# Gaps of 64 bytes between weight chunks in SBUF, and a residual added in place, in a LoRA + mixture-of-experts kernel on one core

## The chip, the cores and the metric

The kernel runs on one core of one Trainium2 chip. The metric is the device time of one execution in microseconds; the median of the runs shown stands for a version.

## The reference

Eight items (B = 8) of 256 tokens with 256 channels pass through two residual layers. Reduced to what matters:

```python
# layer 0: linear layer with a mixture of LoRA adapters (E = 8, R = 16)
out  = einsum('btc,oc->bto', x, W_base) + b_base
lora = einsum('bter,eor,be->bto', einsum('btc,erc->bter', x, As), Bs, cond_8)
x = x + (out + lora * 2.0)
# layer 1: two experts of eight for each item, and a shared expert (H = 256, I = 1024)
w, sel = top_k(softmax(cond_8), 2); w = w / w.sum(-1)
mlp(x, g, u, d) = (gelu(x @ g) * (x @ u)) @ d
x = x + sum_over_selected(w_e * mlp(x, skill_e)) + mlp(x, shared)
```

Everything is float32. The kernel keeps that precision on TensorE by splitting each operand into a high part (rounded to the fp32r type) and a low part (the remainder), and it makes each product out of three matmuls: low weights by high data, high weights by low data, high weights by high data.

## The kernel before, in words

The data lie transposed: channels on the 128 partitions, tokens along the free dimension. The program works on four pairs of items (`PAIRS` = 4, loop variable `it`), and an item's activations are two tiles of 128 channels by 256 tokens.

A pair is worked off in 24 steps, of three in a group: one shared step and two routed steps, and this eight times (`KINDS`). Shared step j uses chunk j of the shared expert (128 of its 1024 hidden units: 3072 bytes per partition for gate, up and down weights), on both items at once, so its matmuls stream 512 columns. Routed step n uses one quarter of one selected expert of one item (two chunks, 6144 bytes per partition), and its matmuls stream 256 columns. `gate_up(it, s)` makes the gate and up products of step s, and `down(it, s - LAG)` with `LAG` = 2 makes the down products of the step two before. A shared step has 18 matmuls (12 for gate and up, 6 for down), a routed step has 36 (24 and 12). On TensorE the order in a group is therefore: gate and up of the shared step, down of a routed step, gate and up of a routed step, down of a routed step, gate and up of a routed step, down of the shared step.

The shared weights are split once, in the first pair, and stay in `s_hi` and `s_lo` (8 chunks each). The expert quarters pass through `w_raw` (4 buffers, filled by DMA) into `w_hi` and `w_lo`, each with `SPLIT` = 4 slots; quarter n lies in slot n % 4. ScalarE writes the high part, VectorE the low part, two routed steps ahead. ScalarE makes GELU, VectorE the product `hid`, and these are split into `hid_hi` and `hid_lo` (three buffers of 2048 bytes). Layer 0 of the next pair is fitted between the steps of the present one: `lora` (12 matmuls of 256 columns, weights `a_hi`/`a_lo`, data `mixed_b_hi`/`mixed_b_lo`) after step 6, `layer0` (24 matmuls of 256 columns, weights `w0_hi`/`w0_lo`, data `x_hi`/`x_lo`) after step 11, and VectorE makes `x1` of the next pair in steps 13 and 14 (`x1_make`). `x1`, `x1_hi` and `x1_lo` each have two halves, used in turn by even and odd pairs.

At the end of a pair VectorE adds `x1` to the two PSUM accumulators `out_ps0` and `out_ps1` (`residual`, done in step 1 of the next pair) and writes the tile `y`; SyncE stores `y` to HBM (`store_y`, issued before the seventh quarter load of the next pair).

**Where tiles lie.** The program allots the SBUF tiles one behind the other in the order of their `sb(...)` lines, each rounded up to a multiple of 32 bytes. So distances between tiles follow from the sizes alone. What is used below is the distance in bytes per partition from the streamed data to the weights, taken modulo 512. In the kernel before all weight parts that a matmul takes begin at multiples of 512 bytes within `s_hi`, `s_lo`, `w_hi` and `w_lo`, and these four tiles are multiples of 512 long; the data parts begin at multiples of 1024 within `x1_hi` and `x1_lo` or `hid_hi` and `hid_lo`. From `x1_hi` to `s_hi` there are 21312 bytes, 320 modulo 512; `hid_offset`, an unused tile of 48 words, puts `hid_hi` at the same place modulo 512 as `x1_hi`. So every matmul of the 24 steps has its weights at 320 modulo 512 from its data. For `lora` the distance from `mixed_b_hi` to `a_hi` is 0 modulo 512, and for `layer0` that from `x_hi` to `w0_hi` is 352.

The order of work is written out by hand for each engine; semaphores tie the engines together. The functions that the diff touches follow.

Of the kernel before, what the change touches and what calls it, by code (L numbers as in the profile page):

```python
# [6 lines left out]
def cond_resid_kernel(nc, x, small, base_wT, experts, shared, outT, B, E):  # L7
# [15 lines left out]
    F32, F32R, BF16, U32 = mybir.dt.float32, mybir.dt.float32r, mybir.dt.bfloat16, mybir.dt.uint32  # L23
    ALU, ACT, AX = mybir.AluOpType, mybir.ActivationFunctionType, mybir.AxisListType

    P = 128
    H, T = x.shape[0] // B, x.shape[1]
    KH = H // P
    ITEMS = 2
    PT = ITEMS * T  # L30
    IC = KH * T
    PAIRS = B // ITEMS
    CHUNKS = shared.shape[0] // P
    CW = shared.shape[1]
    QUARTERS = experts.shape[0] // (E * P)
    QC = CHUNKS // QUARTERS
    QW = QC * CW
# [10 lines left out]
    assert small.shape == (P, B_AT + H) and PT == 512 and QC * T == PT and CW == 3 * H  # L48

    LAG = 2  # L50
    HB = 3
    RAW = 4
    SPLIT = 4
# [9 lines left out]
    def earlier(it):  # L63

        return not isinstance(it, int) or it >= 1
# [6 lines left out]
    with ctx:  # L72
        def sb(name, shape, dt=F32):
            return ctx.enter_context(nc.sbuf_tensor(name, shape, dt))
# [16 lines left out]
        x1 = sb("x1", [P, 2 * ITEMS * IC])  # L91
# [9 lines left out]
        idle = sb("idle", [P, T], BF16)  # L101

        s_raw = sb("s_raw", [P, CW])
        s_hi, s_lo = sb("s_hi", [P, CHUNKS, CW], F32R), sb("s_lo", [P, CHUNKS, CW], F32R)
        w_raw = sb("w_raw", [P, RAW, QW])
        w_hi, w_lo = sb("w_hi", [P, SPLIT, QW], F32R), sb("w_lo", [P, SPLIT, QW], F32R)
        gelu = sb("gelu", [P, 2, PT])
        hid = sb("hid", [P, 2, PT])
        sb("hid_offset", [P, 48])
        hid_hi, hid_lo = sb("hid_hi", [P, HB, PT], F32R), sb("hid_lo", [P, HB, PT], F32R)  # L110
        y = sb("y", [P, KH, PT])

        def bank(name):
            return ctx.enter_context(nc.psum_tensor(name, [P, PT], F32))
# [3 lines left out]
        out_ps = [bank(f"out_ps{m}") for m in range(KH)]  # L118
# [31 lines left out]
        y_done = sem("y_done")  # L150
# [16 lines left out]
        def x1_pair(tile, it, k):  # L167

            v = tile[:].rearrange("p (n t) -> p n t", t=T)
            start = parity(it) * (ITEMS * KH) + k  # L170
            if isinstance(start, int):
                return v[:, start:start + (ITEMS - 1) * KH + 1:KH, :]
            return v[:, bass.DynSlice(start, ITEMS, KH), :]

        def cols(start, n):
            return slice(start, start + n) if isinstance(start, int) else bass.ds(start, n)
# [4 lines left out]
        @block.sync  # L181
        def _(sp):
            numbers = top_e[:].rearrange("p b n -> p (b n)")

            def load_x(it):
                if earlier(it):

                    sp.wait_ge(x1_done, it * ITEMS)
                sp.dma_start(x_in[:].rearrange("p (n t) -> p n t", t=T),
                             x_v[:, cols(it * (ITEMS * KH), ITEMS * KH), :]).then_inc(x_loaded, 16)  # L190

            def load_shared(j):
                if j >= 1:
                    sp.wait_ge(s_lo_done, j)
                sp.dma_start(s_raw[:], shared[j * P:(j + 1) * P, :]).then_inc(s_loaded, 16)

            def store_y(it):
                for m in range(KH):
                    sp.wait_ge(y_done, it * KH + (m + 1))
                    sp.dma_start(outT_v[:, m, cols(it * PT, PT)], y[:, m, :]).then_inc(y_stored[m], 16)  # L200

            def load_pair(it, first=False, last=False):
                for r in range(ROUTED):
                    if r == RAW + AHEAD and not first:

                        store_y(it - 1)
                    if r == RAW and not last:
                        load_x(it + 1)
                    item, choice = r // (2 * QUARTERS), r // QUARTERS % 2
                    if r % QUARTERS == 0:  # L210
                        if first:
                            sp.wait_ge(chosen, ITEMS if r == 0 else B)
                        e = sp.value_load(numbers[0:1, cols(it * (ITEMS * TOP) + item * TOP + choice, 1)],
                                          min_val=0, max_val=E - 1)
                        row = sp.snap(e * (QUARTERS * P))
                    if not first or r >= RAW:

                        sp.wait_ge(w_lo_done, it * ROUTED + (r - RAW + 1))
                    sp.dma_start(w_raw[:, r % RAW, :], experts[bass.ds(row + (r % QUARTERS) * P, P), :]) \
                      .then_inc(w_loaded[r % RAW], 16)  # L220
                    if first and r % PER_S == PER_S - 1 and 1 + r // PER_S < CHUNKS:
                        load_shared(1 + r // PER_S)

            sp.dma_start(small_in[:], small).then_inc(small_loaded, 16)
            load_x(0)
            sp.dma_start(base[:].rearrange("p (k n) -> p k n", k=KH), base_wT.rearrange("(k p) n -> p k n", p=P)) \
              .then_inc(base_loaded, 16)
            load_shared(0)
            load_pair(0, first=True)
            with sp.Fori(1, PAIRS - 1) as it:  # L230
                load_pair(it)
            load_pair(PAIRS - 1, last=True)
            store_y(PAIRS - 1)
            for m in range(KH):
                sp.wait_ge(y_stored[m], 16 * PAIRS)


        @block.gpsimd
        def _(pool):
            nc.gpsimd.memset(table[:], 0.0).then_inc(table_set, 1)  # L240
            nc.gpsimd.memset(idle[:], 0.0).then_inc(idle_set, 1)
            for i in range(ITEMS):
                pool.wait_ge(x_hi_done, i + 1)
                c = slice(i * IC, (i + 1) * IC)
                nc.gpsimd.tensor_tensor(x_lo[:, c], x_in[:, c], x_hi[:, c].bitcast(F32), ALU.subtract) \
                  .then_inc(x_lo_done, 1)
            pool.wait_ge(s_hi_done, 1)
            nc.gpsimd.tensor_tensor(s_lo[:, 0, :], s_raw[:], s_hi[:, 0, :].bitcast(F32), ALU.subtract) \
              .then_inc(s_lo_done, 1)


# [1 line left out]
        def _(act):  # L253
# [24 lines left out]

            def shared_part(j):
                act.wait_ge(s_loaded, 16 * (j + 1))  # L280
                nc.scalar.activation(s_hi[:, j, :], s_raw[:], ACT.Copy).then_inc(s_hi_done, 1)

            def quarter_part(it, r, known_free=False):
                act.wait_ge(w_loaded[r % RAW], it * (16 * ROUTED // RAW) + 16 * (r // RAW + 1))

                if r >= SPLIT:
                    act.wait_ge(down_done, it * STEPS + (step_of(r - SPLIT) + 1))
                elif not known_free:
                    act.wait_ge(down_done, it * STEPS + (step_of(r - SPLIT + ROUTED) + 1 - STEPS))
                nc.scalar.activation(w_hi[:, r % SPLIT, :], w_raw[:, r % RAW, :], ACT.Copy).then_inc(w_hi_done, 1)  # L290

            def pair(it, first=False, last=False):
                for s, (is_shared, n) in enumerate(KINDS):
# [52 lines left out]
        def _(dve):  # L346
# [40 lines left out]
            def lo_part(out, value, hi):  # L387
                return nc.vector.tensor_tensor(out, value, hi.bitcast(F32), ALU.subtract)  # L388
# [28 lines left out]
            def x1_make(it, i):  # L417

                dve.wait_ge(l0_ready, it * ITEMS + (i + 1))
                for m in range(KH):  # L420
                    ins = nc.vector.scalar_tensor_tensor(  # L421
                        x1_chunk(x1, it, i, m), l0_ps[i][:, m * T:(m + 1) * T], bias[:, m:m + 1],
                        x_in[:, i * IC + m * T:i * IC + (m + 1) * T], ALU.add, ALU.add)
                ins.then_inc(x1_done, 1)
# [4 lines left out]

            def shared_part(j):  # L430
                dve.wait_ge(s_hi_done, j + 1)
                lo_part(s_lo[:, j, :], s_raw[:], s_hi[:, j, :]).then_inc(s_lo_done, 1)

            def quarter_part(it, r):
                dve.wait_ge(w_hi_done, it * ROUTED + (r + 1))
                lo_part(w_lo[:, r % SPLIT, :], w_raw[:, r % RAW, :], w_hi[:, r % SPLIT, :]).then_inc(w_lo_done, 1)

            def residual(it, m):

                if m < KH - 1:  # L440
                    dve.wait_ge(out_ready, it * (KH - 1) + (m + 1))
                else:
                    dve.wait_ge(down_done, it * STEPS + STEPS)
                if earlier(it):
                    dve.wait_ge(y_stored[m], 16 * it)
                nc.vector.tensor_tensor(y[:, m, :].rearrange("p (i t) -> p i t", t=T),
                                        out_ps[m][:].rearrange("p (i t) -> p i t", t=T), x1_pair(x1, it, m),
                                        ALU.add).then_inc(y_done, 1)

            def pair(it, first=False, last=False):  # L450
                for s, (is_shared, n) in enumerate(KINDS):
# [255 lines left out]
```

## Time and profile before

| quantity | value |
|---|---|
| median of 2 runs | 431.96 us (431.71 to 432.21) |
| profiled execution | 431.95 us, of which the span from first to last instruction is 430.1 us |
| TensorE busy | 419.7 us (98%), 3054 matmuls |
| TensorE weight loads | 392.3 us (91%), 3054 |
| VectorE, ScalarE | 282.4 us (66%), 230.0 us (53%) |
| granted TensorE clock | 0.996 of full speed |
| HBM | 56.14 MB read, 2.10 MB written |

Matmuls are pipelined: one is recorded from its issue until its result is there, so consecutive matmuls overlap in the record. The time that a matmul costs in a stream is the distance between the starts of two that follow each other, here called the pace. The 1.85 us between the span and the time of the execution lie outside of the instructions.

### The profile page before, as it was taken

Reading aid. Unit: us, or ns where it says so; the run is one execution under the profiler, and the core shown is the slowest. Engines: PE = TensorE matmul, PEld = TensorE weight load, DVE = VectorE, ACT = ScalarE, POOL = GpSimd, SP = SyncE. Lnnn points to the kernel's source line nnn. Section 1 sums busy time; section 2 is a strip of 40 time slices with the busy share of each in tenths; the row PEclk is TensorE's granted clock in tenths of the full one; section 3 lists DMA queues with packets and bytes.
Section 4 is the critical chain, followed back from the end, with each engine's and each line's share of the span. In section 5 each row is a group of like instructions: output and inputs, shape, how many; then the busy total and the mean of one; then the engine's idle time right before and its main releaser. Section 6 shows DMA issues by size and latency. Waiting matters only on the chain.

```text
span 430.1 us, 8037 instructions
## 1 busy us (share of the span) xinstructions
PE 419.7 (98%) x3054; PEld 392.3 (91%) x3054; DVE 282.4 (66%) x369; ACT 230.0 (53%) x302; POOL 4.9 (1%) x9
## 2 busy tenths in 40 slices
PE   5899999999999999999999999999999999999996
PEld 4899999999999999999999999999999999999995
DVE  5799584886567577466667847568565666665643
ACT  5677463575556455365455745356545545555441
POOL 2100000000000000000000000000000000000000
PEclk9899999999999999999999999999999999999999
DMA  4864541373534442134543324423434543232001
GB/s 144 324 232 185 185 183 41 143 289 118 192 127 149 146 148 92 64 140 148 195 146 133 137 77 142 146 73 117 135 113 148 197 147 117 107 143 77 2 0 50
DMA packets 14076, 58.62 MB, mean 136 GB/s; under 512 B 1376, under 2 KB 3680, under 8 KB 14048
## 3 DMA queue, kind: packets, MB, share of 16 engines
q1 hardware_dynamic: 14048, 58.24, 38.7%
q8 instruction: 19, 0.31, 0.3%
q14 instruction: 9, 0.07, 0.1%
HBM read 56.14 MB, written 2.10 MB: 135 GB/s over the span
## 4 chain that ended last, share of the span: by engine, by line
PE 96%; DVE 1%; DMA 1%; ACT 0%; issue 0%; SPq 0%
PE gate_ps L527 10%; PE out_ps L527 10%; PE up_ps L527 10%; PE gate_ps L528 10%; PE up_ps L528 10%; PE gate_ps L529 10%; PE up_ps L529 10%; PE out_ps L529 10%; PE out_ps L528 10%; PE l_ps L527 1%; PE l_ps L529 1%; PE l_ps L528 1%; DMA x_in<-x 1%; DVE x L421 0%; DVE prob L367 0%; DVE w_lo L388 0%
## 5 line engine op out<-in xcount | busy, mean ns | idle before, releaser
L388 DVE TENSOR_TENSOR w_lo<-w_raw,w_hi 128x1536 fp32r<-128x1536 f32 x64 | 112.2, 1753 | 4.8 <-ACT w_hi L290 4.7
L297 ACT ACTIVATE gelu<-gate_ps 128x512 f32<-128x512 f32 x96 | 57.1, 595 | 98.5 <-PE gate_ps L529 98.5
L290 ACT ACTIVATE w_hi<-w_raw 128x1536 fp32r<-128x1536 f32 x64 | 94.9, 1483 | 0.0
L309 ACT ACTIVATE hid_hi<-hid 128x512 fp32r<-128x512 f32 x96 | 60.6, 631 | 61.7 <-DVE hid L457 42.7
L460 DVE SCALAR_TENSOR_TENSOR hid<-gelu,route_w,up_ps 128x512 f32<-128x512 f32 x64 | 47.7, 745 | 68.4 <-PE up_ps L529 43.7
L388 DVE TENSOR_TENSOR hid_lo<-hid,hid_hi 128x512 fp32r<-128x512 f32 x96 | 65.9, 686 | 19.0 <-ACT hid_hi L309 19.0
L527 PE MATMUL out_ps<-hid_hi,w_lo 128*128 128x256 f32 x256 | 70.9, 277 | 0.0
L529 PE MATMUL gate_ps<-x_hi,w_hi 128*128 128x256 f32 (+1 forms) x256 | 70.8, 277 | 0.0
L529 PE MATMUL up_ps<-x_hi,w_hi 128*128 128x256 f32 (+1 forms) x256 | 70.8, 277 | 0.0
L527 PE MATMUL gate_ps<-x_hi,w_lo 128*128 128x256 f32 (+1 forms) x256 | 70.8, 277 | 0.0
L527 PE MATMUL up_ps<-x_hi,w_lo 128*128 128x256 f32 (+1 forms) x256 | 70.8, 277 | 0.0
L528 PE MATMUL gate_ps<-x_lo,w_hi 128*128 128x256 f32 (+1 forms) x256 | 70.8, 277 | 0.0
L528 PE MATMUL up_ps<-x_lo,w_hi 128*128 128x256 f32 (+1 forms) x256 | 70.8, 277 | 0.0
L528 PE MATMUL out_ps<-hid_lo,w_hi 128*128 128x256 f32 x256 | 70.8, 277 | 0.0
L529 PE MATMUL out_ps<-hid_hi,w_hi 128*128 128x256 f32 x256 | 70.8, 276 | 0.0
L528 PEld LDWEIGHTS out_ps<-hid_lo,w_hi 128*128 128x128 f32 x256 | 48.1, 188 | 1.5
L527 PEld LDWEIGHTS out_ps<-hid_hi,w_lo 128*128 128x128 f32 x256 | 48.1, 188 | 1.4
L527 PEld LDWEIGHTS up_ps<-x_hi,w_lo 128*128 128x128 f32 x256 | 48.2, 188 | 0.0
L527 PEld LDWEIGHTS gate_ps<-x_hi,w_lo 128*128 128x128 f32 x256 | 48.2, 188 | 0.0
L528 PEld LDWEIGHTS up_ps<-x_lo,w_hi 128*128 128x128 f32 x256 | 48.1, 188 | 0.0
L529 PEld LDWEIGHTS gate_ps<-x_hi,w_hi 128*128 128x128 f32 x256 | 48.1, 188 | 0.0
L529 PEld LDWEIGHTS up_ps<-x_hi,w_hi 128*128 128x128 f32 x256 | 48.1, 188 | 0.0
(78 smaller groups left out, 622.4 us busy)
## 6 DMA issues: line engine op xcount, KB each, us to landing
w_raw<-experts SPq DMA_DIRECT2D x64, 768.0 KB, 4.5
s_raw<-shared SPq DMA_DIRECT2D x8, 384.0 KB, 3.1
x_in<-x SPq DMA_DIRECT2D x4, 512.0 KB, 4.8
outT<-y SPq DMA_DIRECT2D x8, 256.0 KB, 2.7
small_in<-small SPq DMA_DIRECT2D x1, 293.0 KB, 2.8
base<-base_wT SPq DMA_DIRECT2D x1, 256.0 KB, 4.8
```

The source lines that it names most:

```text
L290: nc.scalar.activation(w_hi[:, r % SPLIT, :], w_raw[:, r % RAW, :], ACT.Copy).then_inc(w_hi_done, 1)
L297: nc.scalar.activation(gelu[:, s % 2, :], gate_ps[s % 2][:], ACT.Gelu_apprx_tanh) \
L309: nc.scalar.activation(hid_hi[:, s % HB, :], hid[:, s % 2, :], ACT.Copy).then_inc(hid_hi_done, 1)
L388: return nc.vector.tensor_tensor(out, value, hi.bitcast(F32), ALU.subtract)
L460: ins = nc.vector.scalar_tensor_tensor(hid[:, s % 2, :], gelu[:, s % 2, :], w, up_ps[s % 2][:], ALU.mult, ALU.mult)
L527: nc.tensor.matmul(out, wl, xh, start=start, stop=False)
L528: nc.tensor.matmul(out, wh, xl, start=False, stop=False)
L529: return nc.tensor.matmul(out, wh, xh, start=False, stop=stop)
```

## The change

It does two things.

- Behind each chunk of `s_hi` and `s_lo` and behind each slot of `w_hi` and `w_lo` there are now 16 unused words (64 bytes). An unused tile `w_offset` (256 bytes) is put before `w_lo`, and `hid_offset` grows from 192 to 448 bytes; with them the first chunk or slot of each of these tiles, and `hid_hi` and `hid_lo`, lie where they did modulo 512. The reads and writes themselves keep their shapes.
- The residual is added in place in `x1`, the tile `y` is dropped, and the stores read `x1`. `x1_make` of pair `it` now waits, from the third pair on, until the stores of pair `it - 2`, which used the same half of `x1`, are done.

```diff
+    GAP = 16
@@
-        s_hi, s_lo = sb("s_hi", [P, CHUNKS, CW], F32R), sb("s_lo", [P, CHUNKS, CW], F32R)
+        s_hi, s_lo = sb("s_hi", [P, CHUNKS, CW + GAP], F32R), sb("s_lo", [P, CHUNKS, CW + GAP], F32R)
         w_raw = sb("w_raw", [P, RAW, QW])
-        w_hi, w_lo = sb("w_hi", [P, SPLIT, QW], F32R), sb("w_lo", [P, SPLIT, QW], F32R)
+        w_hi = sb("w_hi", [P, SPLIT, QW + GAP], F32R)
+        sb("w_offset", [P, 4 * GAP])
+        w_lo = sb("w_lo", [P, SPLIT, QW + GAP], F32R)
         gelu = sb("gelu", [P, 2, PT])
         hid = sb("hid", [P, 2, PT])
-        sb("hid_offset", [P, 48])
+        sb("hid_offset", [P, 7 * GAP])
         hid_hi, hid_lo = sb("hid_hi", [P, HB, PT], F32R), sb("hid_lo", [P, HB, PT], F32R)
-        y = sb("y", [P, KH, PT])
@@ store_y
-                    sp.dma_start(outT_v[:, m, cols(it * PT, PT)], y[:, m, :]).then_inc(y_stored[m], 16)
+                    sp.dma_start(outT_v[:, m, cols(it * PT, PT)].rearrange("p (i t) -> p i t", t=T), x1_pair(x1, it, m)) \
+                      .then_inc(y_stored[m], 16)
@@ x1_make
                 dve.wait_ge(l0_ready, it * ITEMS + (i + 1))
+                if not isinstance(it, int) or it >= 2:
+                    for m in range(KH):
+                        dve.wait_ge(y_stored[m], 16 * (it - 1))
@@ residual
-                if earlier(it):
-                    dve.wait_ge(y_stored[m], 16 * it)
-                nc.vector.tensor_tensor(y[:, m, :].rearrange("p (i t) -> p i t", t=T),
-                                        out_ps[m][:].rearrange("p (i t) -> p i t", t=T), x1_pair(x1, it, m),
-                                        ALU.add).then_inc(y_done, 1)
+                nc.vector.tensor_tensor(x1_pair(x1, it, m), out_ps[m][:].rearrange("p (i t) -> p i t", t=T),
+                                        x1_pair(x1, it, m), ALU.add).then_inc(y_done, 1)
```

The other lines of the diff take the slices `:CW` and `:QW` where a whole chunk or slot is written.

TensorE, ScalarE and GpSimd keep every row of their order. On VectorE the waits move. This is the residual inside the loop over pairs, before (`y` is the old tile, `x` is `x1`):

```order
127 L445 ISA [waits out_ready]
128 L446 REGISTER_ALU [waits y_stored0]
129 L446 ISA
130 L446 TENSOR_TENSOR y<-out_ps,x 128x512
131 L443 ISA
132 L446 ISA [waits y_stored1,down_done]
133 L446 TENSOR_TENSOR y<-out_ps,x 128x512
```

And the same place after:

```order
127 L450 REGISTER_ALU [waits out_ready]
128 L450 REGISTER_ALU
129 L450 ISA
130 L450 TENSOR_TENSOR x<-out_ps,x 128x2x256
131 L449 ISA
132 L450 ISA [waits down_done]
133 L450 TENSOR_TENSOR x<-out_ps,x 128x2x256
```

The waits for the stores have gone from here. They stand now ahead of `x1_make`, in the same loop, 76 rows further on; this is that place before and then after:

```order
206 L421 REGISTER_ALU [waits l0_ready]
207 L421 ISA
208 L421 SCALAR_TENSOR_TENSOR x<-l_ps,small_in,x_in 128x256
209 L421 ISA
210 L421 SCALAR_TENSOR_TENSOR x<-l_ps,small_in,x_in 128x256
```

```order
206 L427 REGISTER_ALU [waits y_stored1,y_stored0,l0_ready]
207 L427 ISA
208 L427 SCALAR_TENSOR_TENSOR x<-l_ps,small_in,x_in 128x256
209 L427 ISA
210 L427 SCALAR_TENSOR_TENSOR x<-l_ps,small_in,x_in 128x256
```

The number of instructions there is the same; one wait has become three. On SyncE's queue the stores keep their place among the loads, and the first of the two has two register instructions more ahead of it.

## Rows read from the trace of the kernel before

**Rows 1.** Part 1 of the page: busy time, share of the span, instructions

```profile
PE 419.7 (98%) x3054; PEld 392.3 (91%) x3054; DVE 282.4 (66%) x369; ACT 230.0 (53%) x302; POOL 4.9 (1%) x9
```

**Rows 2.** Part 4 of the page: the chain that ended last, by engine

```profile
PE 96%; DVE 1%; DMA 1%; ACT 0%; issue 0%; SPq 0%
```

**Rows 3.** Groups of TensorE instructions: count, busy us, mean ns of one

```profile
L527 PE MATMUL out_ps<-hid_hi,w_lo 128*128 128x256 f32 x256 | 70.9, 277 | 0.0
...
L528 PE MATMUL out_ps<-hid_lo,s_hi 128*128 128x512 f32 x64 | 25.3, 396 | 0.0
...
L528 PEld LDWEIGHTS out_ps<-hid_lo,w_hi 128*128 128x128 f32 x256 | 48.1, 188 | 1.5
```

**Rows 4.** Timeline, second pair: start us, duration us, engine; a load beside a matmul

```profile
150.04 0.28 PE L528 MATMUL up_ps<-x_lo,w_hi 128*128 x1
150.04 0.19 PEld L529 LDWEIGHTS up_ps<-x_hi,w_hi 128*128 128x128 f32 x1
```

**Rows 5.** Timeline of TensorE, second pair, the first matmul of each stretch

```profile
146.36 0.28 PE L527 MATMUL l_ps<-mixed_b_hi,a_lo 128*128 128x256 f32 x1
...
147.80 0.28 PE L527 MATMUL gate_ps<-x_hi,w_lo 128*128 x1
...
154.87 0.40 PE L527 MATMUL out_ps<-hid_hi,s_lo 128*128 128x512 f32 x1
...
159.07 0.28 PE L527 MATMUL out_ps<-hid_hi,w_lo 128*128 128x256 f32 x1
...
160.44 0.28 PE L527 MATMUL gate_ps<-x_hi,w_lo 128*128 x1
...
167.24 0.39 PE L527 MATMUL out_ps<-hid_hi,s_lo 128*128 128x512 f32 x1
...
168.63 0.29 PE L527 MATMUL l_ps<-x_hi,w_lo 128*128 128x256 f32 x1
...
171.48 0.39 PE L527 MATMUL gate_ps<-x_hi,s_lo 128*128 x1
```

**Rows 6.** Two stretches by engine: busy us (count), then granted clock, DMA share, GB/s

```profile
core 0: us, PE busy (x) PEld busy (x) DVE busy (x) ACT busy (x) POOL busy (x), PEclk, DMA share, GB/s
147.80:154.87 7.07, 7.07 (x63) 7.07 (x61) 3.02 (x3) 3.83 (x5) 0.00 (x0) 1.00 0.05 12
159.07:167.24 8.17, 8.17 (x74) 8.17 (x73) 5.89 (x8) 5.63 (x9) 0.00 (x0) 1.00 0.23 89
```

**Rows 7.** Timeline: first stores, `x1_make` of the third pair, end of the program

```profile
126.42 0.97 SPq L200 DMA_DIRECT2D outT<-y  x2
...
181.69 0.87 DVE L421 SCALAR_TENSOR_TENSOR x<-l_ps,small_in,x_in 128x256 f32 x2
...
425.51 1.37 DVE L446 TENSOR_TENSOR y<-out_ps,x 128x512 f32<-128x512 f32 x2 [1.25 <-PE out_ps L529]
...
426.23 1.03 SPq L200 DMA_DIRECT2D outT<-y  x2
```

**Rows 8.** Part 6 of the page: DMA issues, KB each, us to landing

```profile
x_in<-x SPq DMA_DIRECT2D x4, 512.0 KB, 4.8
outT<-y SPq DMA_DIRECT2D x8, 256.0 KB, 2.7
...
base<-base_wT SPq DMA_DIRECT2D x1, 256.0 KB, 4.8
```

More of the change, by code:

```diff
@@ L247, in _ @@
             pool.wait_ge(s_hi_done, 1)
-            nc.gpsimd.tensor_tensor(s_lo[:, 0, :], s_raw[:], s_hi[:, 0, :].bitcast(F32), ALU.subtract) \
+            nc.gpsimd.tensor_tensor(s_lo[:, 0, :CW], s_raw[:], s_hi[:, 0, :CW].bitcast(F32), ALU.subtract) \
               .then_inc(s_lo_done, 1)
@@ L280, in shared_part @@
                 act.wait_ge(s_loaded, 16 * (j + 1))
-                nc.scalar.activation(s_hi[:, j, :], s_raw[:], ACT.Copy).then_inc(s_hi_done, 1)
+                nc.scalar.activation(s_hi[:, j, :CW], s_raw[:], ACT.Copy).then_inc(s_hi_done, 1)
             def quarter_part(it, r, known_free=False):
@@ L289, in quarter_part @@
                     act.wait_ge(down_done, it * STEPS + (step_of(r - SPLIT + ROUTED) + 1 - STEPS))
-                nc.scalar.activation(w_hi[:, r % SPLIT, :], w_raw[:, r % RAW, :], ACT.Copy).then_inc(w_hi_done, 1)
+                nc.scalar.activation(w_hi[:, r % SPLIT, :QW], w_raw[:, r % RAW, :], ACT.Copy).then_inc(w_hi_done, 1)
             def pair(it, first=False, last=False):
@@ L431, in shared_part @@
                 dve.wait_ge(s_hi_done, j + 1)
-                lo_part(s_lo[:, j, :], s_raw[:], s_hi[:, j, :]).then_inc(s_lo_done, 1)
+                lo_part(s_lo[:, j, :CW], s_raw[:], s_hi[:, j, :CW]).then_inc(s_lo_done, 1)
             def quarter_part(it, r):
                 dve.wait_ge(w_hi_done, it * ROUTED + (r + 1))
-                lo_part(w_lo[:, r % SPLIT, :], w_raw[:, r % RAW, :], w_hi[:, r % SPLIT, :]).then_inc(w_lo_done, 1)
+                lo_part(w_lo[:, r % SPLIT, :QW], w_raw[:, r % RAW, :], w_hi[:, r % SPLIT, :QW]).then_inc(w_lo_done, 1)
             def residual(it, m):
```

## The prediction

> **What bounds the kernel now.** I read the busy shares first: TensorE is busy for 419.7 of 430.1 us, VectorE for 66%, ScalarE for 53% [rows 1]. The chain of waits agrees, since 96% of it is TensorE [rows 2]. So the end moves only with the number of matmuls, with their pace, or with the short stretches at start and end. The reader should see in those two views that an engine with a third of its time idle can't be where this change pays or costs.
>
> The next question is what a matmul costs. The groups give 277 ns for one of 256 columns and 396 ns for one of 512 [rows 3], but these are durations with the pipeline's latency in them. The pace comes from the timeline, from the start of one stretch to the start of the next, divided by the number of matmuls between [rows 5]. All matmuls there are of 256 or 512 columns, and TensorE waits for nothing in them:
> - `lora`, 12 of 256 columns, from 146.36 to 147.80: 1.44 us, 120 ns each.
> - the routed stretch behind it (gate and up, down, gate and up, 60 matmuls), from 147.80 to 154.87: 7.07 us, 117.8 ns each.
> - 18 of 512 columns, from 154.87 to 159.07: 4.20 us, 233.3 ns each.
> - the same kinds of 60 routed matmuls, from 160.44 to 167.24: 6.80 us, 113.3 ns each.
> - `layer0`, 24 of 256 columns, from 168.63 to 171.48: 2.85 us, 118.8 ns each.
>
> So there are three paces for the same size, and two of them for the very same lines. The stretches by engine say what doesn't make them [rows 6]: the granted clock is 1.00 in both routed ones, the 2.4 GHz level. VectorE is busy for 3.02 of 7.07 us (43%) and DMA for 0.05 in the slow one, against 5.89 of 8.17 us (72%) and 0.23 in the quick one. Traffic of other engines would make it the other way round. What is left is TensorE's own two streams: the timeline shows the load of the next weights starting at the very moment at which the running matmul starts, 150.04 both [rows 4]. The distance between the addresses of the two streams, modulo 512, is 0 in `lora`, 352 in `layer0`, and 320 in all of the steps. The pace is 120, 118.8 and 113.3, so 320 is the best of the three that the trace has. And a stretch at 0 leaves the routed matmuls behind it at 117.8, until a matmul of 512 columns comes. That is a reading of three places; no row proves that the address is the cause.
>
> **The change part by part.** The trace has 9 groups of 256 routed matmuls like the first of [rows 3], 2304 in all, so 576 for each of the four slots. By the code the shared steps have 576 matmuls less the 12 that the first step does in halves, 564, and 72 for each chunk from 1 to 7.
>
> *Gaps.* They add no instruction. They move the weights: slot n is now at 320 + 64n from its data, so 320, 384, 448 and 0 modulo 512, and chunk j at 320 + 64j, so 320, 384, 448, 0, 64, 128, 192, 256. The data stay. So 1728 of the routed and 504 of the shared matmuls get a distance that they did not have. Only one of these distances stands in the trace, 0, and it is priced by `lora`: 120 - 113.3 = 6.7 ns. The others have bounds alone:
> - for 256 columns at 384 or 448 the nearest rows are `layer0` at 352 (+5.5) and `lora` at 0 (+6.7) above, and nothing lower than the present pace below. I can't exclude a gain, so I take as its bound the same size with the other sign, -6.7. I take 0, the value of the distance 320 that they share most of their path with, and keep both ends.
> - for 512 columns no row has another distance than 320. I scale by columns, 13.4 ns for distance 0, and keep -13.4 to +13.4. One price for a gain does come from rows: two matmuls of 256 columns take 226.6 ns, one of 512 takes 233.3, so 6.7 ns of each 512 is above what the same columns cost otherwise.
>
> The sum in the likeliest case: slot 3 at distance 0, 576 x 6.7 = 3.9 us. Behind it, in the groups with even j, stands the gate and up part of slot 1, 24 matmuls at 117.8 for 113.3, as behind `lora`: 15 such groups x 24 x 4.5 = 1.6 us. (With odd j slot 3 is directly ahead of the 512 columns, and nothing is left over.) Chunk 3: 72 x 13.4 = 1.0 us. Together +6.5 us on TensorE. There is no cover for it: TensorE is the chain.
>
> What the Trainium skill says speaks against any effect. The page "SBUF — State Buffer", section "SBUF: two separate sides", says that PE, ACT and DVE's own port pair never wait on anyone, and "TensorE: Matmul & The Clock Gate", section "Step-by-step: what each phase is for", says that loading the next tile's weights doesn't take read bandwidth from the running matmul because the two have read ports of their own. By these the pace can't hang on a distance and the sum would be 432.0 us; the trace does show the same lines at 117.8 and 113.3 ns at one clock, which the rule leaves without a cause.
>
> *Slices.* ScalarE and VectorE write a chunk or slot of the same size at another start; nothing is added. Should a write take longer, it has 28% of VectorE's time as cover in the quick routed stretch [rows 6]. 0.
>
> *Residual in place.* The same two VectorE instructions, which read PSUM and `x1` as before and write `x1` instead of `y`. They stand in step 1 of the next pair, with VectorE off the chain; only the last two are on it. From 425.51 the two last for 1.37 us [rows 7], and I expect the same for a write in two pieces. Between 0 and +0.1, taken 0.
>
> *The moved wait.* Queued behind it on VectorE are `x1_make`, `x1_lo`, then `hid` of the next step, for which TensorE waits. It asks for stores that are long done: those of the first pair were issued at 126.42 and land 2.7 us later [rows 7, 8], and `x1_make` of the third pair, the first that waits for them, starts at 181.69. That leaves 52 us. The price is two more waits already met, four times at most: 0. If the cover were gone, the first to be late would be `hid` of the next step, which TensorE takes two steps on, some 8 us at 4.2 us a step (18 x 233.3 ns); what is later than that would count in full.
>
> *The stores.* They now move pieces of 1 KB instead of 2 KB. The one that counts is the last, issued in the piece from 426.23. Landing takes 2.7 us with 2 KB pieces; `base` is 256 KB in 1 KB pieces and takes 4.8 us, but it is queued behind the 512 KB of `x_in` [rows 8]. So 0 to +2.1, and I take +0.2, near to the first, since the last store has no load ahead of it. The two register instructions on SyncE are within that.
>
> Sum against the profiled execution of 431.95 us, which is the median of 431.96 but for 0.01: 431.95 + 6.5 + 0.2 = **438.6 us**, slower by 1.5%. About 2%, 8.6 us, is what a measurement of this kernel can tell from no change, so this counts as the same.
>
> **The rivals.**
>
> *B, addresses don't matter*, and the three paces come from something else, such as the order of instructions ahead of a stretch, which the change keeps. For it speaks that the same lines at the same distance have two paces. Against it, that `lora` and `layer0` are the ones that are slow from their first matmul on. 432.0 to 432.5 us.
>
> *C, every distance but 320 is as bad as the two others in the trace.* Low end: 1728 routed at +4.5 = 7.8 us, nothing in the shared steps, 439.9. High end: 1728 x 6.7 = 11.6, slot 0's gate and up behind slot 2, 384 x 4.5 = 1.7, and 504 x 13.4 = 6.8, together 20.1, 452.2. If the pattern repeats after 128 bytes, half of the slots and chunks are at a bad place: 1152 x 6.7 + 288 x 13.4 = 11.6, 443.7. I take 444. For it speaks that two of two other distances are slower.
>
> *D, faster: 320 is itself a bad place, above all for 512 columns.* TensorE reads two streams; with all chunks at one distance they meet in the same way 564 times, at 233.3 ns against the 226.6 of two halves. With eight distances only one chunk keeps that. Its price is 504 x 6.7 = 3.4 us from the shared steps alone, 428.8; it decides in the shared steps as soon as the mean over the chunks is below 233.3 and the routed pace doesn't rise by a quarter of that. The low end has the routed slots 1 to 3 better by 6.7 and the chunks by 13.4: 11.6 + 6.8 = 18.4 us, 413.8. I take 425. Against it speaks that no row shows a pace under 113.3 over a stretch.
>
> The Trainium skill has a floor for this side, in "TensorE: Matmul & The Clock Gate", section "Back-to-back issue gap": N/2.4 + 2.5 ns for an isolated gap, 109.2 for 256 columns and 215.8 for 512. An estimate from that page alone is 2304 x 4.1 + 564 x 17.5 = 19.3 us, 412.7, which the rows neither reach nor exclude.
>
> **How the numbers follow.** The forecast A has 0.30, B 0.20, C 0.22, D 0.28. A's own range is 435 to 441. The range that should hold 8 in 10 reaches from D's middle to C's upper half: 421 to 448 us, which leaves out about 0.1 below and 0.06 above. Faster by over 2% is under 423.3 us: more than half of D, 0.16. Slower by over 2% is over 440.6: nearly all of C and the edge of A, 0.26. The rest, 0.58, is within 2%.
>
> **What would show each step.** In the profile of the changed kernel, the start-to-start pace of the routed stretches, slot by slot: A has slot 3 at 120, slots 0 and 2 at 113.3, and slot 1 behind slot 3 at 117.8; B has 113.3 everywhere but behind `lora`; C has 118 to 120 in slots 1 to 3. The pace of the shared steps chunk by chunk: A has only chunk 3 above 233.3, D has most of them below. `lora` and `layer0` should keep 120 and 118.8, as their tiles don't move. VectorE shouldn't wait for a store ahead of `x1_make`, and the last store should land within 3 us. What would make the prediction wrong: the effect isn't periodic in 512 bytes; the state of the two streams when a stretch begins counts for more than the distance; or the pace of 512 columns reacts to the distance in another measure than that of 256.

## The result and the profile after

| | before | after |
|---|---|---|
| time of the execution | 431.96 us (431.71 to 432.21, 2 runs) | 439.9 us (437.73 to 442.07, 2 runs) |
| ratio after to before | | 1.0174, 95% interval 1.0105 to 1.0243 |
| profiled execution, span | 431.95 us, 430.1 us | 442.07 us, 438.5 us |

The change makes the kernel slower by 1.7%. The forecast was 438.6 us.

First the page of the changed kernel: its busy shares, which answer to [rows 1], and its granted clock in 40 slices of the span.

```profile
PE 428.1 (98%) x3054; PEld 402.0 (92%) x3054; DVE 283.0 (65%) x369; ACT 230.0 (52%) x302; POOL 4.9 (1%) x9
...
PEclk9799999999999999999999999999999999999999
```

TensorE has the same 3054 matmuls and is 8.4 us longer busy, and the span is 8.4 us longer; the busy times of the other engines moved by 0.6 us at most. About 1 us of it isn't the change's: the second slice has a clock of 0.7, and the stretch from TensorE's first matmul to the first gate product took 16.6 us for 15.6. This start took between 13.6 and 16.7 us in the profiled executions of all the kernels below, so a single execution can differ by up to 3 us there. The clock goes with it: in the kernel before it is 15.6 us with a granted clock of 0.84 from 11 to 22 us, and 13.6 us with 1.00 in one whose `lora` and `layer0` lie as before (all at 192, below).

The execution also spent 3.6 us outside the span for 1.85; the other run of the changed kernel has a clock of 0.999, a span of 435.7 us and 2.0 us outside, and one run of the kernel before has 3.9 us outside. From the first gate product to the last matmul it is 416.46 us for 409.15, 7.3 us more, and that is what the change did on TensorE.

The next fence is TensorE's timeline in the third pair after the change: the first matmul of each stretch (start us, duration us). In order: gate and up of chunk 1; down from slot 0; gate and up from slot 2; down from slot 1; gate and up from slot 3; down of chunk 1; gate and up of chunk 2; down from slot 2. Behind the "..." the same from chunk 3 on. It answers to [rows 5].

```profile
237.91 0.39 PE L530 MATMUL gate_ps<-x_hi,s_lo 128*128 x1
240.70 0.28 PE L530 MATMUL out_ps<-hid_hi,w_lo 128*128 128x256 f32 x1
242.07 0.28 PE L530 MATMUL gate_ps<-x_hi,w_lo 128*128 x1
244.79 0.28 PE L530 MATMUL out_ps<-hid_hi,w_lo 128*128 128x256 f32 x1
246.22 0.28 PE L530 MATMUL gate_ps<-x_hi,w_lo 128*128 x1
249.09 0.39 PE L530 MATMUL out_ps<-hid_hi,s_lo 128*128 128x512 f32 x1
250.48 0.39 PE L530 MATMUL gate_ps<-x_hi,s_lo 128*128 x1
253.24 0.28 PE L530 MATMUL out_ps<-hid_hi,w_lo 128*128 128x256 f32 x1
...
264.49 0.39 PE L530 MATMUL gate_ps<-x_hi,s_lo 128*128 x1
267.21 0.28 PE L530 MATMUL out_ps<-hid_hi,w_lo 128*128 128x256 f32 x1
268.62 0.28 PE L530 MATMUL gate_ps<-x_hi,w_lo 128*128 x1
271.45 0.29 PE L530 MATMUL out_ps<-hid_hi,w_lo 128*128 128x256 f32 x1
272.88 0.28 PE L530 MATMUL gate_ps<-x_hi,w_lo 128*128 x1
275.75 0.40 PE L530 MATMUL out_ps<-hid_hi,s_lo 128*128 128x512 f32 x1
```

Divide each distance of starts by its matmuls (12 shared gate and up, 12 down, 24 gate and up of a routed step). Behind chunk 1: slot 2 takes 2.72 us / 24 = 113.3 ns, slot 1 1.43 / 12 = 119, slot 3 2.87 / 24 = 119.6. Behind chunk 3: slot 0 takes 1.41 / 12 = 118 and slot 2 2.83 / 24 = 118, where slot 2 had 113.3 two groups before. And the gate and up of the shared steps, always at 233.3 before, are at 2.79 / 12 = 232.5 for chunk 1 (233.2 with a third digit of the starts, so no change), 2.76 / 12 = 230 for chunk 2 and 2.72 / 12 = 226.7 for chunk 3.

Over the whole trace, start to start, with the distance modulo 256 (chunks 0 and 4, 1 and 5, 2 and 6, 3 and 7 agree within 0.1 ns, so the period is 256 bytes and not 512):

| | distance | mean pace | against before |
|---|---|---|---|
| slot 0 | 64 | 115.2 ns | +0.7 us |
| slot 1 | 128 | 118.6 ns | +2.7 us |
| slot 2 | 192 | 116.4 ns | +1.6 us |
| slot 3 | 0 | 119.8 ns | +3.6 us |
| shared steps | all four | 228.1 ns (at 0) to 232.7 ns (at 64) | -1.3 us |

The sum is +7.3 us, the whole difference from the first gate product on.

The other parts of the change, in VectorE's and SyncE's timeline and in the list of DMA issues, against [rows 7, 8]:

```profile
185.05 0.87 DVE L427 SCALAR_TENSOR_TENSOR x<-l_ps,small_in,x_in 128x256 f32 x2
...
433.81 1.41 DVE L450 TENSOR_TENSOR x<-out_ps,x 128x512 f32<-128x512 f32 x2 [1.32 <-PE out_ps L532]
...
outT<-x SPq DMA_DIRECT2D x8, 256.0 KB, 2.8
```

`x1_make` waits for nothing, the last residual takes 1.41 us for 1.37, and the stores land in 2.8 us for 2.7.

### The profile page after: what moved, and what is told of

It is laid out like the page before. It is cut to its first block, busy times and chain, and to the rows that moved or that the text cites. A ratio compares the mean times of both kernels' runs of the same rounds, so it can differ in the third digit from the quotient of the medians.

```text
span 438.5 us, 8039 instructions
## 1 busy us (share of the span) xinstructions
PE 428.1 (98%) x3054; PEld 402.0 (92%) x3054; DVE 283.0 (65%) x369; ACT 230.0 (52%) x302; POOL 4.9 (1%) x9
## 4 chain that ended last, share of the span: by engine, by line
PE 96%; DVE 1%; DMA 1%; ACT 0%; issue 0%; SPq 0%
PE out_ps L530 10%; PE out_ps L531 10%; PE out_ps L532 10%; PE gate_ps L530 10%; PE up_ps L530 10%; PE gate_ps L532 10%; PE up_ps L532 10%; PE gate_ps L531 10%; PE up_ps L531 10%; PE l_ps L530 1%; PE l_ps L532 1%; PE l_ps L531 1%; DMA x_in<-x 1%; DVE x L427 0%; DVE prob L370 0%; DVE w_lo L391 0%
## 5 line engine op out<-in xcount | busy, mean ns | idle before, releaser
L530 PE MATMUL out_ps<-hid_hi,w_lo 128*128 128x256 f32 x256 | 71.9, 281 | 0.0
L532 PE MATMUL out_ps<-hid_hi,w_hi 128*128 128x256 f32 x256 | 71.9, 281 | 0.0
L531 PE MATMUL out_ps<-hid_lo,w_hi 128*128 128x256 f32 x256 | 71.9, 281 | 0.0
L532 PE MATMUL up_ps<-x_hi,w_hi 128*128 128x256 f32 (+1 forms) x256 | 71.7, 280 | 0.0
L530 PE MATMUL up_ps<-x_hi,w_lo 128*128 128x256 f32 (+1 forms) x256 | 71.7, 280 | 0.0
L530 PE MATMUL gate_ps<-x_hi,w_lo 128*128 128x256 f32 (+1 forms) x256 | 71.7, 280 | 0.0
L532 PEld LDWEIGHTS out_ps<-hid_hi,w_hi 128*128 128x128 f32 x256 | 48.3, 189 | 0.0
```

The lines of the kernel that those rows point to most:

```text
L530: nc.tensor.matmul(out, wl, xh, start=start, stop=False)
L531: nc.tensor.matmul(out, wh, xl, start=False, stop=False)
L532: return nc.tensor.matmul(out, wh, xh, start=False, stop=stop)
```

## The experiments

Two theories were set against each other. T1: the distance modulo 256 between the weights being loaded and the data being streamed sets the pace. T2: it is the change of place from slot to slot. Unless said otherwise the kernels are the one before with other unused tiles. "Routed" and "shared" are the sums over the 2304 routed matmuls and the 564 of 512 columns, start to start, in the profiled execution, in us; before they are 262.1 and 131.5, after 270.7 and 130.2. Each ratio is against runs of the kernel before that were made beside it, with medians of 431.95 to 433.44 us.

| kernel | median us | ratio to before, 95% interval | routed | shared |
|---|---|---|---|---|
| in place alone | 434.24 | 1.0025 (0.9987 to 1.0063) | 262.1 | 131.5 |
| gaps in shared chunks alone | 435.57 | 1.0058 (1.002 to 1.0095) | 267.0 | 130.3 |
| gaps in routed slots alone | 442.36 | 1.0193 (1.0124 to 1.0262) | 272.3 | 131.5 |
| shared at 0, routed at 64 | 439.13 | 1.0138 (1.0059 to 1.0218) | 271.4 | 128.7 |
| all at 0 | 445.93 | 1.0334 (1.0235 to 1.0434) | 276.2 | 128.8 |
| all at 128 | 446.42 | 1.0345 (1.0256 to 1.0435) | 273.7 | 133.8 |
| all at 192 | 429.21 | 0.9914 (0.9871 to 0.9956) | 261.8 | 129.1 |
| all moved by 64 bytes | 432.05 | 0.9982 (0.9931 to 1.0034) | 262.3 | 131.5 |
| all at 160 | 449.84 | 1.0415 (1.0178 to 1.0651) | 276.4 | 134.3 |
| all at 224 | 439.53 | 1.0176 (1.0022 to 1.033) | 268.8 | 131.6 |
| shared at 0, routed at 192 | 436.51 | 1.0084 (1.0036 to 1.0132) | 270.6 | 128.3 |
| all at 192, layer 0 too | 438.48 | 1.0131 (1.0056 to 1.0206) | 271.5 | 129.4 |

The shared sums at 128 and 160 hold one stall of TensorE each, 2.0 and 2.3 us idle between the second and the third pair, with nothing but "issue" as its releaser; why it came in these two isn't known, and it has no part in the paces.

### The residual in place, alone

```diff
-    GAP = 16
+    GAP = 0
-        sb("w_offset", [P, 4 * GAP])
-        sb("hid_offset", [P, 7 * GAP])
+        sb("hid_offset", [P, 48])
```

> The residual in place, the moved wait and the stores from x1 alone; no gaps. T1 (the distance of weights from streamed data, modulo 256 bytes, sets the pace) and T2 (the change of place from chunk to chunk and slot to slot costs, whatever the distance) both expect the time of before, 432.0 us, up to 0.5 us more for the last store, with 113.3 ns for 256 columns and 233.3 ns for 512. If the in-place residual had a share in the loss, this would be 434 us or more.

TensorE's timeline of that kernel, the 72 routed matmuls of one group from the first start to that of the next matmul of 512 columns:

```profile
187.37 0.28 PE L529 MATMUL out_ps<-hid_hi,w_lo 128*128 128x256 f32 x1
...
195.53 0.39 PE L529 MATMUL out_ps<-hid_hi,s_lo 128*128 128x512 f32 x1
```

8.16 us / 72 = 113.3 ns, as before, both sums are those of before, and from the first gate product to the last matmul it is 409.14 us for 409.15. The ratio is 0.25% up and its interval holds 1, so 10 runs do not tell it from nothing. The residual in place has no part in the loss on TensorE.

### The gaps, one kind at a time

The first kernel is the changed one with this edit; in the second the chunks of `s_hi` and `s_lo` go back to `CW` and the slots keep their gap.

```diff
-        w_hi = sb("w_hi", [P, SPLIT, QW + GAP], F32R)
-        sb("w_offset", [P, 4 * GAP])
-        w_lo = sb("w_lo", [P, SPLIT, QW + GAP], F32R)
+        w_hi = sb("w_hi", [P, SPLIT, QW], F32R)
+        w_lo = sb("w_lo", [P, SPLIT, QW], F32R)
-        sb("hid_offset", [P, 7 * GAP])
+        sb("hid_offset", [P, 48])
```

> After with the gaps behind the chunks of the shared expert alone; all routed slots at 64 modulo 256 from their data. T1: the shared steps gain what they gained in after (1.3 us), chunks 3 and 7 at 226.7 ns, and the routed matmuls go back to 113.3 ns except behind chunks 2, 3, 6 and 7, where the state left over makes 117.8; 431 to 434 us. T2: the shared steps lose nothing, the same 431 to 432.

> After with the gaps in the routed slots alone; all shared chunks at 64 modulo 256. T1: slot 3 at 120 ns, slot 1 near 118 to 119, slot 2 near 116, slot 0 at 113.3 or, left over, 117.8; the routed loss of after, 8.4 us, less what the shared chunks left over; 438 to 441 us. T2 expects the same here; a loss under 4 us would say that the gaps in the shared chunks had made the routed matmuls slow.

The gaps in the shared chunks alone, timeline from chunk 6, which lies at 192 modulo 256, and then from chunk 7, at 0: gate and up of the chunk, the 72 routed matmuls, the next shared ones.

```profile
196.05 0.39 PE L529 MATMUL gate_ps<-x_hi,s_lo 128*128 x1
198.80 0.28 PE L529 MATMUL out_ps<-hid_hi,w_lo 128*128 128x256 f32 x1
206.97 0.39 PE L529 MATMUL out_ps<-hid_hi,s_lo 128*128 128x512 f32 x1
...
208.34 0.40 PE L529 MATMUL gate_ps<-x_hi,s_lo 128*128 x1
211.08 0.28 PE L529 MATMUL out_ps<-hid_hi,w_lo 128*128 128x256 f32 x1
219.56 0.40 PE L529 MATMUL out_ps<-hid_hi,s_lo 128*128 128x512 f32 x1
```

No routed slot has moved against its data here, all are at 64. Behind the first chunk of the two they take 8.17 / 72 = 113.5 ns, behind the one at distance 0 they take 8.48 / 72 = 117.8. So a routed matmul's pace hangs on what ran before it too. The routed steps lose 4.9 us by that alone, and the shared ones gain 1.2. I had expected 431 to 434, with the slow pace behind chunks 2, 3, 6 and 7; it is 435.6, and the slow pace stands behind chunks 3 and 4, and 7 and 0, two groups each time, and `lora` brings it too. In the other kernel the routed steps lose 10.2 us, more than the 8.6 in the changed kernel: there the moved shared chunks take part of the loss away. Slot 2, expected near 116 ns, has a mean of 117.8, and the 442.4 us lie above the 438 to 441 that I had expected.

```profile
190.79 0.28 PE L530 MATMUL out_ps<-hid_hi,w_lo 128*128 128x256 f32 x1
...
199.34 0.40 PE L530 MATMUL out_ps<-hid_hi,s_lo 128*128 128x512 f32 x1
```

With the gaps in the slots alone, the 72 take 8.55 us, 118.8 ns.

### All at one distance

Only the sizes of two unused tiles differ: one of 48, 16, 32, 24 or 40 words ahead of `s_raw`, and `hid_offset` shortened by as many, for 0, 128, 192, 160 and 224 modulo 256. The one for 128:

```diff
+        sb("s_offset", [P, 16])
         s_raw = sb("s_raw", [P, CW])
-        sb("hid_offset", [P, 48])
+        sb("hid_offset", [P, 32])
```

> No gaps, y as before; all weights of the 24 steps at 0 modulo 256 from their data, constantly. T1: 2304 routed matmuls at 120 for 113.3 ns, 15.4 us more; 564 of 512 columns at 226.7 for 233.3, 3.8 us less; 443.6 us. T2 (only changing places cost): 432.0.

> As the one at 0, but all at 128 modulo 256. T1 from the slots and chunks of after at that distance: routed about 119 ns, 13 us more; 512 columns 233, no change; 445 us. T2: 432.0.

> All at 192 modulo 256. T1 from after: routed 115.6 to 117.8 ns, 5 to 10 us more; 512 columns about 230, 2 us less; 435 to 440 us. T2: 432.0.

The same three starts (shared gate and up, the 72 routed, the next of 512 columns) in the kernel at 0 and then in that at 128; rows of the one at 192 stand further below.

```profile
189.38 0.39 PE L527 MATMUL gate_ps<-x_hi,s_lo 128*128 x1
192.10 0.28 PE L527 MATMUL out_ps<-hid_hi,w_lo 128*128 128x256 f32 x1
200.73 0.40 PE L527 MATMUL out_ps<-hid_hi,s_lo 128*128 128x512 f32 x1
```

```profile
199.36 0.39 PE L528 MATMUL gate_ps<-x_hi,s_lo 128*128 x1
202.16 0.28 PE L528 MATMUL out_ps<-hid_hi,w_lo 128*128 128x256 f32 x1
210.70 0.39 PE L528 MATMUL out_ps<-hid_hi,s_lo 128*128 128x512 f32 x1
```

At 0: 226.7 ns for 512 columns and 8.63 / 72 = 119.9 for 256. At 128: 233.3 and 8.54 / 72 = 118.6. No slot or chunk changes place modulo 256 in them, so T2 falls and T1 holds: 3% come and go with 192 or 64 unused bytes. The kernel at 192 was better than the slots at 192 had promised: 429.2 us where I had expected 435 to 440, and 0.9% faster than before. From the first gate product to the last matmul it is 406.72 us for 409.15, 2.4 us or 0.6% less, nearly all in the shared steps; the start of that profiled execution took 13.6 us for 15.6 at another clock, as said above, so 0.6% is what the trace shows for the layout.

### Every tile moved by 64 bytes

An unused tile of 16 words ahead of `x_in`; all distances stay.

> The kernel before with 64 unused bytes ahead of x_in, so that every tile lies 64 bytes further and all distances stay. T1 (distance): no change, 113.3 and 233.3 ns, 432.0 us. T3 (the absolute place of the weights counts, with a period of 256 bytes): the routed matmuls go to the pace of slot 1 in after, about 118.5 ns, 444 us.

```profile
186.72 0.28 PE L528 MATMUL out_ps<-hid_hi,w_lo 128*128 128x256 f32 x1
...
194.89 0.39 PE L528 MATMUL out_ps<-hid_hi,s_lo 128*128 128x512 f32 x1
```

8.17 / 72 = 113.5 ns and 432.05 us. Moved by 64 bytes the absolute address doesn't count, the distance does.

### In between: 160 and 224

> No gaps, all weights of the 24 steps at 160 modulo 256 from their data, between 128 (445 us) and 192 (429 us). If the distance counts in units of 64 bytes, 160 goes with 128 and gives about 445 us, or with 192 and gives 429 us. If it counts smoothly, something near 118 ns for 256 columns and 231 ns for 512, 439 to 441 us, since layer0 at 96 has 118.8 ns.

> As before it, at 224 modulo 256, between 192 (113.3 and 229 ns) and 0 (120 and 226.7 ns). In units of 64 bytes: 429 us as at 192. Smoothly: 116.5 and 228 ns, 436 us.

Timelines of the kernel at 160 and of that at 224:

```profile
187.75 0.39 PE L528 MATMUL gate_ps<-x_hi,s_lo 128*128 x1
190.55 0.28 PE L528 MATMUL out_ps<-hid_hi,w_lo 128*128 128x256 f32 x1
199.19 0.40 PE L528 MATMUL out_ps<-hid_hi,s_lo 128*128 128x512 f32 x1
```

```profile
186.89 0.40 PE L528 MATMUL gate_ps<-x_hi,s_lo 128*128 x1
189.69 0.28 PE L528 MATMUL out_ps<-hid_hi,w_lo 128*128 128x256 f32 x1
198.09 0.40 PE L528 MATMUL out_ps<-hid_hi,s_lo 128*128 128x512 f32 x1
```

At 160 it is 120.0 and 233.3 ns, at 224 it is 116.7 and 233.3. Neither of my two pictures fits both: 32 bytes aside from 192 both sizes get slower on both sides, so the unit is no larger than 32 bytes and the course isn't a smooth one.

### Which pace a stretch leaves behind

Three kernels on this. The first two put the shared chunks at 0, where 512 columns are quickest, and the routed slots at 64 or at 192.

```diff
+        sb("s_offset", [P, 48])
         s_raw = sb("s_raw", [P, CW])
@@
+        sb("w_offset", [P, 16])
         w_raw = sb("w_raw", [P, RAW, QW])
```

That is the one for 64; for 192 `w_offset` has 48 words and `hid_offset` 16.

> No gaps, y as before; an unused tile ahead of s_raw and one ahead of w_raw put all shared chunks at 0 modulo 256 from their data and leave the routed slots at 64. T1: all 564 matmuls of 512 columns at 226.7 ns for 233.3, 3.8 us less; the down part of the routed step behind each shared one at 117.9 as behind chunks 3 and 7 in after, 31 x 12 x 4.5 ns = 1.7 us more; 429.9 us. If the state left over lasts through the whole routed stretch, 2304 x 4.5 ns = 10.4 us more than 428.2, 438.6. T2: no change of place anywhere, so 432.0.

> Shared chunks constantly at 0, routed slots constantly at 192 modulo 256. If a distance of 0 leaves a slow state behind only for routed slots at 64 (as in the run with shared at 0 and routed at 64), this has 113.3 and 226.7 ns and takes 429.2 less 564 x 2.2 ns, 428.0 us. If the state left over makes 117.8 ns at 192 as well, 2304 x 4.5 ns more, 438 us.

With the routed slots at 64:

```profile
186.26 0.39 PE L529 MATMUL gate_ps<-x_hi,s_lo 128*128 x1
188.98 0.28 PE L529 MATMUL out_ps<-hid_hi,w_lo 128*128 128x256 f32 x1
197.47 0.40 PE L529 MATMUL out_ps<-hid_hi,s_lo 128*128 128x512 f32 x1
```

226.7 ns for 512 columns, as hoped, but 8.49 / 72 = 117.9 ns for the 72 routed ones, and so in all groups: it gains 2.8 us in the shared steps and loses 9.3 in the routed. With the routed slots at 192, four starts in the first pair: the 60 routed matmuls behind `lora`, then the 72 behind a shared gate and up:

```profile
43.11 0.28 PE L529 MATMUL gate_ps<-x_hi,w_lo 128*128 128x256 f32 x1
49.91 0.40 PE L529 MATMUL out_ps<-hid_hi,s_lo 128*128 128x512 f32 x1
...
54.01 0.28 PE L529 MATMUL out_ps<-hid_hi,w_lo 128*128 128x256 f32 x1
...
62.49 0.40 PE L529 MATMUL out_ps<-hid_hi,s_lo 128*128 128x512 f32 x1
```

6.80 / 60 = 113.3 ns behind `lora`, 8.48 / 72 = 117.8 behind 512 columns at 0. The best distance of each size alone is not the best pair. Counted modulo 512, a routed step of this kernel has its gate and up at 192 and its down part at 448 (the tile sizes ahead of `hid_hi` move it by 256), and both run at 113.3 ns in the first of these stretches and at 117.8 in the second, so nothing speaks for a longer period with 256 columns either.

The last kernel is that with all at 192 and moves `lora` and `layer0` to 192 as well:

```diff
+        sb("mixed_b_offset", [P, 16])
         mixed_b_hi, mixed_b_lo = sb("mixed_b_hi", [P, 2 * H], F32R), sb("mixed_b_lo", [P, 2 * H], F32R)
@@
+        sb("w0_offset", [P, 8])
         w0_hi, w0_lo = sb("w0_hi", [P, 2, KH * H], F32R), sb("w0_lo", [P, 2, KH * H], F32R)
```

> The kernel with all steps at 192 modulo 256, and lora and layer0 of each pair moved to 192 as well (they were at 0 and 96). Distance alone: 144 matmuls at 113.3 for 119 to 120 ns, 0.9 us less, 428.3 us. In the kernel with all at 192 the first pair ran its routed matmuls at 117.8 ns until lora, at another distance, stood between, and all of them at 113.3 ns afterwards. If it is that interruption which clears the slow state, it doesn't come now and the routed matmuls stay at 117.8 ns, up to 2304 x 4.5 ns = 10.4 us more, 439 us.

All at 192, layer 0 where it was, in the first pair: shared gate and up (12), routed down (12), `lora` (12), then the 60 routed matmuls.

```profile
37.51 0.39 PE L528 MATMUL gate_ps<-x_hi,s_lo 128*128 128x512 f32 x1
40.25 0.28 PE L528 MATMUL out_ps<-hid_hi,w_lo 128*128 128x256 f32 x1
41.66 0.28 PE L528 MATMUL l_ps<-mixed_b_hi,a_lo 128*128 128x256 f32 x1
43.09 0.28 PE L528 MATMUL gate_ps<-x_hi,w_lo 128*128 128x256 f32 x1
49.89 0.39 PE L528 MATMUL out_ps<-hid_hi,s_lo 128*128 128x512 f32 x1
```

And the same place with layer 0 at 192 too:

```profile
37.88 0.39 PE L530 MATMUL gate_ps<-x_hi,s_lo 128*128 128x512 f32 x1
40.63 0.28 PE L530 MATMUL out_ps<-hid_hi,w_lo 128*128 128x256 f32 x1
42.04 0.28 PE L530 MATMUL l_ps<-mixed_b_hi,a_lo 128*128 128x256 f32 x1
43.41 0.28 PE L530 MATMUL gate_ps<-x_hi,w_lo 128*128 128x256 f32 x1
50.47 0.39 PE L530 MATMUL out_ps<-hid_hi,s_lo 128*128 128x512 f32 x1
```

In both, 512 columns take 2.74 or 2.75 us / 12 = 229 ns and the down part ahead of `lora` 1.41 / 12 = 118. In the first `lora` is slow, 1.43 / 12 = 119 ns, and the 60 behind it run at 6.80 / 60 = 113.3, which then holds to the end of the program. In the second `lora` is quick, 1.37 / 12 = 114, and the 60 behind it stay at 7.06 / 60 = 117.7, and all others too: routed 271.5 us for 261.8. The instructions and the distances in the 24 steps are the same in the two. It was the interruption at another distance that brought the quick pace. So that the kernel with all at 192 comes out ahead at all hangs on `lora` lying at 0: with it at 192 the routed steps take 9.7 us more.

## Why the prediction was right, and where it wasn't

The sum was near, +6.7 us forecast for a median 7.9 us up; on TensorE +6.5 was forecast and +7.3 came in the steps. That it was so near is partly luck: the routed slots came to +8.6 us for +5.5, and the shared steps to -1.3 for +1.0, so two misses of 3.1 and 2.3 us stood against each other.

- *What bounds.* Right: all that the change cost came through TensorE's pace, with the count of matmuls, the clock in the steps and the waits as before.
- *The distance is the cause, and a stretch leaves a pace behind.* Both were read out of three places of [rows 5], and both are shown now: the first by the kernels at one distance and by the one moved by 64 bytes, the second by the gaps in the shared chunks alone and by the two kernels at 192. Rival B is out. The prediction's rule for the second, slow behind a stretch at 0 until a matmul of 512 columns comes, was too simple: in the kernel with the gaps in the shared chunks alone the 12 matmuls of chunk 4 at 64 didn't end the slow pace, and with the slots at 192 `lora` at 0 brought the quick one.
- *Slot 3 at 0.* +3.9 us forecast, +3.6 measured.
- *Slot 1.* +1.6 us was forecast as left over behind slot 3. It measured +2.7, and the cause was another: 128 is a slow distance by itself, 118.6 ns with all at 128. This step failed, since I took 0 for the distances without a row.
- *Slots 2 and 0.* 0 forecast, +1.6 and +0.7 measured. Both have a good distance, 192 and 64, and are slow where the stretch before left them slow, as behind chunk 3 above.
- *The shared steps.* This step failed in its sign. +1.0 us was forecast for chunk 3, by scaling the price of 256 columns; it measured -1.3 us over all chunks, and distance 0, the bad one for 256 columns, is the best one for 512 (226.7 ns). The half of rival D that spoke of 512 columns had the sign, but its 3.4 us came to 1.3: chunks 0, 1, 4 and 5 hardly moved.
- *The period.* The prediction counted modulo 512; chunk 7 at 256 behaves as chunk 3 at 0, and it is 256. For the slots it made no difference.
- *Residual, wait, stores.* 0, 0 and +0.2 forecast. In the profile nothing waits, the last residual takes 0.04 us more, and the stores land 0.1 us later; in the runs of this part alone nothing can be told from 0.
- *A rule of the Trainium skill.* By the Trainium skill, "SBUF — State Buffer", section "SBUF: two separate sides", PE waits on no one, and by "TensorE: Matmul & The Clock Gate", section "Step-by-step: what each phase is for", loading the next weights takes no SBUF read bandwidth from the running matmul. The kernel with all at 0 differs from the one before in two unused tiles alone and is 3.3% slower, at 120 ns for 113.3. The measurement decides: here either the two streams of TensorE got in each other's way, or something else did that follows the distance between them. The 109.2 and 215.8 ns that N/2.4 + 2.5 gives for an isolated gap, by the Trainium skill, "TensorE: Matmul & The Clock Gate", section "Back-to-back issue gap", were reached by no kernel; the lowest paces over a stretch are 113.3 and 226.7. To take that gap for a floor, as the prediction did, was the prediction's own reading.

What stays open is the mechanism. The unused tiles also move what ScalarE and VectorE read and write against TensorE's data, and no run holds those places fixed while the weights move; that the two paces come with the same tiles in the same places (the gaps in the shared chunks alone) speaks against a part of theirs but doesn't exclude it. The runs show the pace as a function of distance and of what ran before; which part of the memory or of TensorE makes it they don't show.

## What to carry to other kernels

Where TensorE bounds and its matmuls follow each other without a gap, divide the timeline's starts by the count of matmuls and compare stretches of one size; differences of a few per cent at one clock point to where the operands lie. Padding that gives slots or chunks different places gives them different paces, and a slow one can carry over into its neighbours. Try a constant distance with one unused tile instead (here all at 192 beats both kernels: ratio to before 0.9914, 0.9871 to 0.9956, and 0.6% less in the steps of its profile), and read the pace in the trace after every later change of the layout, since 32 bytes or an interruption elsewhere can turn it.

## What the runs showed of the hardware

- Paces at granted clock 1.00, weights from data modulo 256, for routed matmuls of 256 columns and the gate and up of 512 columns, all fp32r: at 0 120.0 and 226.7 ns (228.4 with only the gaps in the shared chunks); at 64 113.3 or 117.8 and 233.3; at 128 118.6 (120.0 in the group behind `layer0`) and 233.3; at 160 120.0 and 233.3; at 192 113.3 or 117.8 and 228.8; at 224 116.7 and 233.3.
- At 64 and at 192 matmuls of 256 columns have two lasting paces. In the kernel before, all at 64, `lora` at 0 left the slow one three times of three and the 18 matmuls of 512 columns behind it brought the quick one back. With the steps at 192, `lora` at 0 left the quick one, and 512 columns at 192 left whichever there was. 512 columns at 0 left the slow one at 64 and at 192. It isn't a simple rule of the last stretch: in the changed kernel slot 0 at 64 was quick behind `lora` (113.5 ns), and with the gaps in the shared chunks alone it was slow behind chunk 4 at 64, which followed chunk 3 at 0.
- The traffic of VectorE, ScalarE and DMA doesn't go with the pace: in the kernel before the slow stretch had less of it [rows 6], and with the gaps in the shared chunks alone the quick stretch from 198.80 and the slow one from 211.08 have the same 4.40 us of VectorE, 4.41 and 4.46 us of ScalarE, and a DMA share of 0.29 and 0.44.
